# Splitting the late weight and key loads of an eight-core decoder layer into one piece a step

**Profile.** One profiled execution on the slowest core, in us unless ns is written; L12 is line 12 of the kernel. 1 busy time (PEld: TensorE's weight loads), 2 busy tenths in 40 slices (PEclk: granted clock), 3 DMA queues, 4 the chain that ended last, 5 costly groups with the idle time before them and its releaser, 6 DMA issues.

```text
span 402.5 us, 13404 instructions; the slowest of 8 cores (394.1 to 402.5 us)
## 1 busy us (share of the span) xinstructions
PE 331.6 (82%) x4815; PEld 207.7 (52%) x4815; DVE 333.8 (83%) x1123; ACT 266.5 (66%) x761; POOL 206.4 (51%) x593
## 2 busy tenths in 40 slices
PE   8699999979999999999999999999999730025864
PEld 3344555545555556555555566556587510024764
DVE  5178798978999999999999999997455489999594
ACT  3335799878999899889988899889723631013310
POOL 1112145565678767777777867877763210472200
PEclk9699999998999999999999999999966885555558
DMA  2974774697947753554345434420000200000000
GB/s 62 188 135 100 99 143 84 127 171 92 169 82 96 107 119 81 102 117 107 80 95 110 92 82 85 82 54 5 3 2 0 104 1 1 0 2 5 2 5 29
DMA packets 90041, 30.38 MB, mean 75 GB/s; under 512 B 75768, under 2 KB 89080, under 8 KB 89848
## 3 DMA queue, kind: packets, MB, share of 16 engines
q1 hardware_dynamic: 89832, 29.45, 38.9%
q10 hardware_dynamic: 144, 0.07, 0.1%
HBM read 11.94 MB, written 0.26 MB: 30 GB/s over the span
## 4 chain that ended last, share of the span: by engine, by line
PE 51%; DVE 14%; ACT 14%; issue 12%; POOL 4%; DMA 2%; SPq 1%; POOLq 0%; DVEq 0%; ACTq 0%
PE psum L1210 13%; PE psum L1159 9%; ACT qk_parts L554 5%; ACT p L608 5%; PE psum L1241 4%; PE psum L1171 4%; DVE nmax L800 3%; PE psum L1216 3%; PE psum L1082 3%; PE psum L1272 3%; DMA bias_t<-in_L_attn_b_proj 2%; PE psum L1235 2%; PE psum L1328 2%; PE psum L1254 2%; DVE top L918 1%
## 5 line engine op out<-in xcount | busy, mean ns | idle before, releaser
L800 DVE TENSOR_REDUCE nmax<-psum 128x4 f32<-128x512 f32 x256 | 171.7, 676 | 12.3 <-PE psum L1210 11.1
L608 ACT ACTIVATE p<-psum 128x512 f32<-128x512 f32 x256 | 147.9, 610 | 16.5 <-PE psum L1216 15.3
L1210 PE MATMUL psum<-k,q 32*128 32x128 bf16 x1024 | 91.2, 215 | 10.6 <-ACT p L608 4.7
L1216 PE MATMUL psum<-q,k 32*128 32x128 bf16 x1024 | 93.9, 217 | 0.6 <-ACT p L608 0.5
L1210 PEld LDWEIGHTS psum<-k,q 32*128 32x128 bf16 x1024 | 55.6, 92 | 73.1 <-issue 38.7
L1159 PE MATMUL psum<-p,vp 128*32 128x256 f32 x1024 | 69.6, 389 | 0.2 <-ACT p L608 0.2
L1216 PEld LDWEIGHTS psum<-q,k 32*128 32x128 bf16 x1024 | 56.1, 93 | 3.6 <-ACT p L608 2.0
L479 POOL TENSOR_TENSOR qk_parts<-qk_rest,qk_parts 128x128 bf16<-128x128 f32 x32 | 14.6, 457 | 71.8 <-ACT qk_parts L554 71.8
L554 ACT ACTIVATE qk_parts<-psum 128x384 bf16<-128x384 f32 x64 | 27.9, 488 | 25.0 <-PE psum L1241 22.0
L1159 PEld LDWEIGHTS psum<-p,vp 128*32 128x32 f32 x1024 | 26.8, 110 | 18.5 <-ACT p L608 0.7
L1241 PE MATMUL psum<-w_qkv,xT_all 128*128 128x384 f32 x64 | 27.5, 512 | 0.0
(11 more groups left out here) (180 smaller groups left out, 740.6 us busy)
## 6 DMA issues: line engine op xcount, KB each, us to landing
xT_all<-in_xT SPq DMA_DIRECT2D x8, 256.0 KB, 3.6
x_all<-in_x SPq DMA_DIRECT2D x8, 256.0 KB, 3.3
cT_all<-in_ctxT SPq DMA_DIRECT2D x8, 240.0 KB, 3.7
c_all<-in_ctx SPq DMA_DIRECT2D x8, 240.0 KB, 3.7
iota_t<-const_iota SPq DMA_DIRECT2D x1, 1024.0 KB, 4.8
gel<-in_L_ffn_key_in SPq DMA_DIRECT2D x4, 128.0 KB, 8.1
k<-qk_parts SPq DMA_TRANSPOSE x32, 3.3
q<-qk_parts SPq DMA_TRANSPOSE x32, 3.5
```

The source lines that it names most:

```text
L608: nc.scalar.activation(p32[:, k, :], st_bank[k % 2][:, :], ACT.Exp, scale=SCALE).then_inc(s1["exp_ok"], 1)
L800: nc.vector.tensor_reduce(nmax[b % 2][:, MC * k:MC * k + MC], s_bank[k % 2][:, :].rearrange("q (g k) -> q g k", g=MC), AX.X, ALU.max, nega ...
L1210: last_s = mm(s_bank[at % 2][:, cols], q4[scored % DEEP][rows, slot, :], k4[scored % DEEP][rows, slot, :], start=True, stop=True)
L1216: last_st = mm(st_bank[k % 2][:, cols], k4[b % DEEP][rows, slot, :], q4[b % DEEP][rows, slot, :], start=True, stop=True)
```

**Old kernel.**

- median of 3 runs: 405.04 us (402.49 to 407.95)
- the profiled execution's own time: 404.25 us
- its span, slowest core (core 2): 402.5 us
- spans of the eight cores: 394.1 to 402.5 us
- PE, DVE, ACT busy: 82%, 83%, 66% of the span
- DMA: 30.38 MB, mean 75 GB/s

**Reference program.**

```python
x = layernorm(x + differential_attention(x))     # 16 heads, two maps each, head width 4
x = layernorm(x + cross_attention(x, ctx))       # 120 context rows
# expert stage ("ffn")
xn = batchnorm(x) * gamma + beta
q = xn @ w_q.T                                    # w_q: (2*8*128, 128) float32, 1 MB
sim = einsum('pbnhd,hkpd->pbnhk', q, keys)        # 2 x 8 heads x 32 keys
# top 8 of each, top 8 of the 64 sums, then gather from key_in and key_out (1024, 128)
o = gelu(einsum('bnd,bnhkd->bnhk', x, key_in[idx])) * softmax(scores)
x = layernorm(x + einsum('bnhk,bnhkd->bnd', o, key_out[idx]))
```

**Patch.** w_q is loaded in 16 pieces of 64 KB (128 rows of 512 B each), one in each of steps 9 to 24, and key_out in its four pieces of 128 KB, one in each of steps 25 to 28. The place of the loads within a step (behind the transposing transfers, ahead of the step's input load), their bytes and their row length are as before. TensorE's one wait for w_q counts all 16 pieces.

```diff
-            def key_loads(dst, src, s):
+            def key_loads(dst, src, s, parts=range(JJ)):
 
                 v = src.rearrange("(i jj j) d -> jj i (j d)", i=NK, jj=JJ)
-                for jj in range(JJ):
+                for jj in parts:
...
             def later_loads(i):
 
-                if i == 9:
-                    sp.dma_start(wq_s[:, :, :], w_q.rearrange("(g k) d -> k g d", k=KD)).then_inc(wq_in, 16)
+                g = i - 9
+                if 0 <= g < 2 * PH:
+                    sp.dma_start(wq_s[:, g, :], w_q[KD * g:KD * g + KD, :]).then_inc(wq_in, 16)
...
-                if i == 11:
-                    key_loads(kout, key_out, kout_in)
+                jj = i - 9 - 2 * PH
+                if 0 <= jj < JJ:
+                    key_loads(kout, key_out, kout_in, range(jj, jj + 1))
...
                 if q == 0:
                     pe.wait_ge(s1["s_max"], SLOTS * B)
-                    pe.wait_ge(wq_in, 16)
+                    pe.wait_ge(wq_in, 16 * 2 * PH)
```

**After the run.** Change in run time: -0.6%.

| | before | changed |
|---|---|---|
| median of 22 runs each | 404.99 us (402.49 to 408.67) | 402.26 us (399.58 to 406.45) |
| ratio, 95% interval | | 0.994 (0.9918 to 0.9961) |
| the profiled execution's own time | 404.25 us | 404.11 us |
| spans of the eight cores in it | 394.1 to 402.5 us | 393.6 to 401.8 us |

By the ratio the change makes the kernel 0.6% faster, some 2.4 us (1.6 to 3.3); the ratio leaves out runs in which the cores of a die ran at a lower clock, and the two medians are 2.7 us apart. The two profiled executions hardly differ in their own time, so the gain can't be read from them as a whole. It has to be read from the stretch in which the loads moved.

What follows compares the result with a forecast made beforehand. The prediction took the attention stage to be bound by the interleaved work of nearly full TensorE, VectorE and ScalarE, plus the w_q stall: 405.0 - 2 = 403 us, less a little for the clock, gave 402.8 us, range 399.5 to 405.6.

Steps and rivals of the forecast that it cites:

- The load of 1 MB is on the path: Attention stage: the w_q load issued at 80.07 us makes core 2's interval 10.86 us, 2.7 us over a usual step.
- The gain lies between the losses of cores 2 and 3: Slowest core sets the time: 2.7 us removed on core 2, 0.95 us on core 3, so a gain of about 2 us.
- The row maxima and the transposing transfers queue up behind the 1 MB: Attention stage: the next step's row maxima and transposing transfers wait behind w_q, landing in an interval 2.7 us too long.
- The clock: Attention stage: the granted clock falls to 0.84 just after TensorE's pause; the sum takes off a little for it.
- The other side: Strongest contrary case: each of twenty steps loses 0.1 to 0.2 us, about 3 us against 2 gained, 406 us; over 2% slower 0.03.
- The output keys move no more than a few tenths: Loads of key_out: spreading them moves nothing more than a few tenths.
- The first readers are far behind the last pieces: End of the spread loads: the first readers come far behind the last pieces, so no new wait appears there.

**Why the prediction was right, and where its steps missed.**

The main cause of the gain: before, the 1 MB of query weights came in one transfer of 2048 rows of 512 B, about 4 us ahead of a small transfer of row maxima that TensorE needs in every step. That load still had 2.6 to 3.9 us to go when the maxima were issued. TensorE went on 4.7 to 6.4 us after their issue, where 4.1 us cost no wait in the changed kernel, and so it paused for 1.4 to 2.2 us on four cores and for 0.6 to 1.2 us on the others. Over three steps the cores lost 0.27 to 4.21 us, 1.86 in the mean. (A loss is what a core took above the 23.63 us of an undisturbed kernel for the three steps around the load, in one profile of each kernel.) With pieces of 128 rows, one a step, that loss is gone on all eight cores, and the kernel takes 402.26 us and not 404.99, ratio 0.994 (0.9918 to 0.9961). With the pieces of query weights alone it took 402.72 us (0.9943, 0.9905 to 0.9981). With the output keys spread alone it took 405.1 us (0.9985, 0.9955 to 1.0015). I forecast 402.8 us.

Point by point:

- The load of 1 MB is on the path, and its cost is what its step takes above a usual one: right. The usual step was read too long. I took 8.13 us from the next interval of core 2. The undisturbed one at that place is 7.95 us, so core 2 lost 2.91 us there and not 2.7, and core 3 1.13 and not 0.95.
- The gain lies between the losses of cores 2 and 3, the slowest two, about 2 us: right in size by luck of the choice. Cores 0 and 4, which I had not summed, lost more: core 0 10.08 + 9.93 us in two intervals against 15.90, which is 4.1 us. Cores 2 and 3 ended last in that profile in part because they began late: their first transfer of row maxima started at 32.2 and 33.4 us, against 29.2 and 29.3 on cores 0 and 4. The slowest core of a run is often one with a large loss. In 64 runs of the kernel before whose cores are on record, the mean core took 399.3 us and the slowest 402.9 (medians); in the 22 of the changed kernel it was 397.4 and 400.4. So the mean core gained 1.9 us, as the mean loss of 1.86 says, and the slowest 2.5. The term was sized from one interval and should have been from all that were disturbed.
- The row maxima and the transposing transfers queue up behind the 1 MB: half wrong. TensorE waited for the maxima; the transposed k and q came late but in time. (With the load put ahead of the transposing transfers TensorE did wait for q, 1.40 us on one core; the kernel took 403.49 us, 0.9989, 0.9951 to 1.0028.) And standing behind the load in one queue is not needed. With the load in ScalarE's queue, 4.7 us ahead of the maxima, the cores lost 1.71 us in the mean, near the 1.86 of before, though two cores had most of it and three had none beyond ScalarE's own issue of the load (0.2 us); the kernel took 404.37 us (0.9971, 0.9934 to 1.0007). 5.8 us ahead it was 0.48 us, and 403.47 us (0.9965, 0.9928 to 1.0003). Nor do the bytes matter alone: 1 MB in 128 rows of 8 KB in the old place, which leaves the weights in a wrong order, lost 0.16 us in the mean, and the kernel took 402.62 us (0.9943, 0.9902 to 0.9984). With long rows the load was also nearer its end when the maxima were issued, 2.0 us in the mean and not 3.3, so how much the rows count by themselves stays open. The Trainium skill, page "DMA: Bandwidth & Descriptors", section "Queues, rings and completion order", says that SyncE and ScalarE each own a queue of rings on the same DMA engines, and no engines of their own; by that rule, another queue is no other road. The trace agrees in that the loss came back, 1.71 us in the mean.
- The clock: named as "a little", and given 0.2 us in the forecast. What the pauses leave of the loss on the three cores that lost most is a third to a half (pauses of 2.08, 2.20 and 1.85 us, losses of 4.21, 3.10 and 4.00), and I put it down to the clock. On core 0 TensorE paused for 2.08 us, from 85.07 to 87.15 us; then the granted clock was 0.50, the level of 1.2 GHz, from 90 to 94 us, and the next interval took 9.93 us against 7.95 with no pause in it. The windows of core 0, from the end of the pause:

```profile
88.00:90.00 2.00, 2.00 (x26) 0.87 (x19) 1.74 (x5) 1.57 (x4) 0.00 (x0) 0.57 0.98 143
90.00:92.00 2.00, 2.00 (x21) 1.47 (x21) 1.37 (x5) 2.00 (x10) 1.04 (x3) 0.50 0.00 0
92.00:94.00 2.00, 2.00 (x16) 1.60 (x14) 1.26 (x4) 0.70 (x4) 1.66 (x6) 0.50 1.08 81
94.00:96.00 2.00, 2.00 (x34) 1.04 (x32) 1.17 (x4) 0.94 (x4) 1.20 (x5) 0.72 1.05 137
```

  TensorE is "busy" for all of these 8 us, with fewer matmuls in them: a full share of busy time at half the clock is lost time that no list of waits shows. On the other five cores the losses don't exceed the pauses. The Trainium skill, page "TensorE: Matmul & The Clock Gate", Part 1, says that TensorE's clock knows two levels, half and full, and that activity is what lifts it; the 0.50 behind a pause agrees. Core 1 paused for 1.06 us and lost 0.76 in all, with no step of 9 us behind it.
- The other side, each of twenty steps loses 0.1 to 0.2 us to its piece: it did not happen. No step with a piece took longer: in the three steps around step 9 the changed kernel lost at most 0.03 us on any core, and the seventeen behind them take the same in both kernels within 0.03 us in the mean. A piece landed in 2.5 us.
- The output keys move no more than a few tenths: right for the kernel before, where spreading them alone changed nothing that can be told. Together with a piece of the query weights in the same step, their burst cost two of eight cores 0.58 and 0.90 us in one step, 0.2 us in the mean, too little to show in the time.
- The first readers are far behind the last pieces: right; even with the whole load as late as step 35, issued at 279.3 us, landed 7.1 us later and read at 291.4, the kernel took 401.51 us (0.9889, 0.9819 to 0.9959, four runs) and no core lost anything around step 9.

What stays open: how the DMA engines share their time between the rows of one load and a small transfer of another queue. The runs show that 2048 short rows hold it up and 128 long ones hardly do, and that a load in another queue can hold it up as well. They don't show the order within an engine, nor what the number of rows does apart from the time that the load takes. Long rows also changed the order in which memory is read, and that was not tried apart.

**What to carry to other kernels.**

In a stage that is paced by small transfers, a background load is judged by how much of it is still under way when the next small one is issued. Its bytes alone don't tell, and another queue doesn't make it harmless: split it, or put it where no small transfer follows; long rows helped here too. Read its cost from the distance between two equal events of each step, on every core, beside an undisturbed step at the same place, and count the steps behind it as well. A pause of 2 us of TensorE can cost 4, as the clock can fall behind it.

**What the runs showed of the hardware.**

- A transfer of 1 MB in 2048 rows of 512 B landed in 6.6 to 7.7 us over eight cores, in 128 rows of 8 KB in 5.4 to 7.1 us. The landing differs by 0.9 us in the mean, and the loss in the steps around it by more than ten times (0.16 against 1.86 us), since the maxima have 4.1 us before anything waits for them, and only what goes beyond that is lost.
- A transfer can hold the engine that issues the next one: behind the 1 MB load, SyncE took 2.98 us to issue a 240 KB load (0.43 us behind 1 MB in 128 rows), and 4.74 us for a transposing transfer that takes it 1.24 us elsewhere.
- In ScalarE's queue, beside the transfers of SyncE's, the same 1 MB load landed in 8.2 to 10.8 us in two kernels, against 6.6 to 8.0 in SyncE's queue in four.
- The granted clock also fell without a cause in the loads. In the changed kernel's core 7 it was 0.50 from 54 to 56 us, ahead of the first piece, and one interval there took 8.74 us against 7.20, while TensorE's longest wait there was 0.4 us:

```profile
52.00:54.00 2.00, 1.54 (x24) 1.08 (x28) 1.42 (x4) 2.00 (x9) 1.23 (x3) 0.97 0.00 0
54.00:56.00 2.00, 2.00 (x29) 0.87 (x22) 1.09 (x3) 0.48 (x1) 1.69 (x5) 0.50 0.65 125
56.00:58.00 2.00, 2.00 (x25) 1.09 (x20) 1.55 (x3) 1.24 (x3) 1.03 (x4) 0.67 0.89 168
```

- The cores don't begin their steps together: the first transfer of row maxima starts between 27.8 and 33.6 us from the span's start. With the losses and the clock, this has a part in which core is the slowest in a run, and it can hide a gain of 2 us in two single profiles.
